# The mixer's input projection taken straight from the graph output, and the second half's token products moved into the first scan

**Profiler page.** How to read it: one execution, slowest core, us unless ns; L and a number is a source line. 1 busy time by engine, 2 the same in 40 slices (tenths; PEclk the granted TensorE clock), 3 DMA queues, 4 the chain that set the end, 5 groups by cost and what they waited for, 6 DMA issues and landing times.

```text
span 605.8 us, 11943 instructions
## 1 busy us (share of the span) xinstructions
PE 505.4 (83%) x4534; PEld 427.4 (71%) x4534; DVE 440.0 (73%) x1439; ACT 267.0 (44%) x753; POOL 151.4 (25%) x136
## 2 busy tenths in 40 slices
PE   1788995999996659969999899899897399988893
PEld 1564653999996648758788788778876367856783
DVE  2356763656566977963897987988887999857577
ACT  3444330040402042144775775865965276445411
POOL 6011004000000320220534533533523161073103
PEclk9989997999999859859999999999998599999957
DMA  8883301500000000000002003000000000000036
GB/s 177 204 184 98 76 1 31 95 1 1 1 1 1 1 0 2 2 0 1 2 2 62 2 1 61 4 1 16 3 1 2 0 2 1 1 2 2 1 80 134
DMA packets 35107, 19.00 MB, mean 31 GB/s; under 512 B 33112, under 2 KB 33560, under 8 KB 35048
## 3 DMA queue, kind: packets, MB, share of 16 engines
q1 hardware_dynamic: 33928, 17.81, 13.6%
q10 hardware_dynamic: 896, 0.20, 0.2%
q0 software_dynamic: 224, 0.19, 0.2%
HBM read 11.32 MB, written 3.21 MB: 24 GB/s over the span
## 4 chain that ended last, share of the span: by engine, by line
PE 57%; DVE 23%; ACT 13%; issue 3%; DMA 2%; SPq 1%; DVEq 0%; ACTq 0%
PE PS L669 8%; ACT XTB L1016 8%; PE PS L643 7%; PE PS L661 7%; PE PS L746 6%; PE PS L719 4%; PE PS L888 4%; ACT UC L972 4%; DVE POS L1357 4%; PE PS L564 3%; PE PS L576 3%; PE PS L757 3%; PE PS L553 2%; DVE UC L1260 2%; PE PS L875 2%
## 5 line engine op out<-in xcount | busy, mean ns | idle before, releaser
L1357 DVE BATCH_NORM_STATS2 POS<-BIG 112x6 f32<-112x64 f32 x672 | 92.9, 211 | 15.4 <-POOL BIG L1187 14.4
L1187 POOL TENSOR_TENSOR BIG<-BIG,XTB 112x512 f32<-112x512 f32 x56 | 71.7, 1280 | 129.1 <-ACT XTB L1016 129.1
L1016 ACT ACTIVATE XTB<-PS,ZT 112x64 f32<-112x64 f32 x448 | 96.1, 396 | 2.9 <-PE PS L669 2.6
L719 PE MATMUL PS<-IDENT,BIG 112*128 112x112 f32 x392 | 58.4, 289 | 39.4 <-DVE BIG L1401 24.1
L972 ACT COPY UC<-PS 128x448 f32<-128x448 f32 x84 | 55.1, 727 | 59.8 <-PE PS L719 59.5
L719 PEld LDWEIGHTS PS<-IDENT,BIG 112*128 112x128 f32 x392 | 44.5, 156 | 51.4 <-DVE BIG L1401 35.3
L669 PE MATMUL PS<-SWD,UC 128*112 128x128 f32 x448 | 68.2, 285 | 1.1 <-ACT XTB L1016 1.1
L961 ACT ACTIVATE UC<-XS,BIAS 128x784 f32<-128x784 f32 x24 | 22.6, 947 | 92.5 <-DVE XS L1322 92.5
L669 PEld LDWEIGHTS PS<-SWD,UC 128*112 128x112 f32 x448 | 53.4, 176 | 8.1 <-ACT XTB L1016 1.7
L888 PEld LDWEIGHTS PS<-R,XS 128*112 128x112 f32 x448 | 49.1, 189 | 6.1 <-issue 5.0
L1147 POOL TENSOR_TENSOR BIG<-BIG,BROW 112x512 f32<-112x512 f32 x14 | 17.2, 1255 | 141.7 <-DVE BIG L1349 141.7
(11 more groups left out here) (186 smaller groups left out, 807.7 us busy)
## 6 DMA issues: line engine op xcount, KB each, us to landing
XS<-in_x SPq DMA_DIRECT2D x16, 588.0 KB
XS<-R SPq DMA_DIRECT2D x8, 448.0 KB, 8.2
out<-BIG SPq DMA_DIRECT2D x16, 196.0 KB, 3.0
POS<-in_pos SPq DMA_DIRECT2D x1, 392.0 KB, 13.9
R<-in_L_ffn_w SPq DMA_DIRECT2D x3, 64.0 KB, 2.2
CM<-in_L_attn_Dm ACTq DMA_DIRECT2D x4, 32.0 KB, 9.7
CM<-in_L_attn_Bm SPq DMA_DIRECT2D x4, 32.0 KB, 11.3
DIG<-in_digit SPq DMA_DIRECT2D x8, 0.7 KB, 4.3
```

The lines of the kernel that those rows point to most:

```text
L719: last = nc.tensor.transpose(PS[:, turn_bank(r, h, k), TT * g:TT * g + TT], T[:, k, 8 * h + 2 * g:8 * h + 2 * g + 2, :], IDENT[0:TT, 0:TT])
L1016: ins = nc.scalar.activation(GEL[:, n % 2, CH * b:CH * b + CH], PS[0:TT, DIRECT_BANK[u], CH * b:CH * b + CH], ACT.Gelu, bias=ZT[:, s % 2, ...
L1187: g_.tensor_tensor(tv, tv, GEL[:, u % 2, :].rearrange("p (b c) -> p b c", b=8), ALU.add).then_inc(gel_used, 1)
L1357: ins = v_.bn_stats(ST[:, h, 8 * k + b, :], src[:, k, 8 * h + b, :])
```

**Timings so far.**

| what | before |
|---|---|
| median of 3 runs | 615.25 us (610.19 to 616.39) |
| profiled execution | 607.76 us, span 605.8 us |
| mean granted TensorE clock | 0.927 of full speed |
| busy TensorE / VectorE / ScalarE / GpSimd | 83% / 73% / 44% / 25% |
| granted clock, 200 to 220, 220 to 230, 260 to 270 us | 0.75, 0.65, 0.50 |
| one block's product of 112 x 512 on TensorE at full clock | 1.13 us |
| one block brought from PSUM by VectorE | 0.69 us |
| statistics of one block / its mean summed / mean taken out | 1.11 / 0.17 / 0.67 us |
| the taps of one half (112 matmuls) standing alone | 5.61 us |
| one block evicted to `UC` by ScalarE | 0.53 us |
| one block's eight GELUs on ScalarE | 1.75 us |

**Task.**

```python
h = relu(agg + b_gcn[2])                    # end of the third graph layer
h = h @ W_out + b_out                       # the tokens, also kept for the residual
...
u = (h - mean(h)) / sqrt(var(h) + 1e-5)     # over the 64 channels
u = u @ Win.T + bin_
for l in range(4):                          # state-space layers, each a scan over the tokens
    y = scan(u, A[l], B[l], C[l]) + u @ D[l].T
    u = layernorm(gelu(y) + u)
u = layernorm(u)
h = h + u @ Wout.T + bout
```

**Modification.** The centring and `W_in` are multiplied into `W_tok` ahead of time (`WTT` by `WCI` into `WL[1]`, and the bias row into `VROW`), since the reciprocal deviation only scales a token. Each block now has two products from the same graph output: one into `RES` as before, and one into `T`, already centred and projected, from a copy of the graph output in time order (`BY_PLACE`, made by ScalarE and GpSimd). The statistics still come from `RES`; they are put in time order by one small matmul with a permutation (`PERM`). `transposes(0, h)` and `win_units` are gone, and the mean is no longer taken out of `RES` at this place. ScalarE adds `b_in` as it evicts the transposes; GpSimd adds it to `T` in blocks (`tokens_biased`), and adds `b_out` to `RES` in steps 1 to 5 instead of during the two first norms. Half 1's products stand in the gaps of `advance(0)`, the taps of half 0 follow their transposes directly, and half 1's transposes stand in blocks 4 to 6 of step 0.

```diff
+FIRST_TURN = [0, 0, 0, 0, 0, 2, 5, 7]
...
+        BY_PLACE = [XTB[:, N * i:N * i + N] for i in range(3)] + [UCP]
...
+            product([(b[0:64, 0:64], CEN[:, 0:64], WIT)], [(WCI, b[0:64, 0:64])], last)
...
+            product([(b[:, 0:64], WTT, WCI)], blocks(lambda s, a: WL[s, 1, s], lambda s: b[s, 0:64]), last)
+            b = bank()
+            product([(b[0:TT, 0:64], BTT, WCI)], [(VROW, b[0:TT, 0:64])], last)
...
+        def placed_copies(eng, copy, h, part):
+
+            if h == 1:
+                eng.wait_ge(tok_mm, UNITS)
+            for g in (2 * part, 2 * part + 1):
+                eng.wait_ge(h_ready, (NG - 1) * NP + HP * h + (2 if part == 0 else g + 1))
+                copy(BY_PLACE[g].rearrange("p (k j c) -> p k c j", j=LC, c=4),
+                     UC[:, HP * h + g, :].rearrange("p (k c j) -> p k c j", j=LC, c=4)).then_inc(placed[part], 1)
...
-            def h1_units(h, k0, k1):
+            def token_units(h, k0, k1):
                 for k in range(k0, k1):
-                    n = h * UNITS + k
...
+                    for w in range(2):
+                        n = h * UNITS + 2 * k + w
+                        pe.wait_ge(h_ready, (NG - 1) * NP + HP * (h + 1))
+                        if n >= 2:
+                            pe.wait_ge(tok_ev, n - 1)
+                        if w == 1 and k == 0:
+                            for done in placed:
+                                pe.wait_ge(done, 2 * h + 2)
+                        for g in range(HP):
+                            tokens = BY_PLACE[g] if w else UC[:, HP * h + g, :]
+                            last = mm(PS[0:TT, n % 2, 128 * g:128 * g + 128], tokens[:, TT * k:TT * k + TT], WL[:, w, :],
+                                      start=True, stop=True)
+                        last.then_inc(tok_mm, 1)
+
+            def by_place(h):
+                if h == 0:
+                    pe.wait_ge(perm_set, 1)
+                pe.wait_ge(rst_set, h + 1)
+                mm(PS[0:TT, root_bank(h), 64:120], PERM, NRM[:, h, 1, :], start=True, stop=True).then_inc(rst_mm, 1)
...
-            def win_units(h):
-                for k in range(NT):
-                    n = h * UNITS + NT + k
-                    evicted(pe, 0, h, k)
-                    pe.wait_ge(tok_ev, n - 1)
-                    token_major(n % 2, h, k, WL[:, 1, :])
-
-            transposes(0, 0)
-            win_units(0)
-            h1_units(1, 0, 2)
+            by_place(0)
             transposes(1, 0)
...
-                for _ in range(IDLE[i]):
+                else:
+                    token_units(1, i, i + 1)
+                for _ in range(IDLE[i] if s > 0 else 0):
...
-            for k in range(2, NT):
-                h1_units(1, k, k + 1)
-                taps(0, 6 * (k - 2), 6 * (k - 1))
+            taps(0, 0, LC)
             advance(0)
-            transposes(0, 1)
-            win_units(1)
-            transposes(1, 1)
...
+                    else:
+                        if k == 4:
+                            by_place(1)
+                        transposes(1, 1, FIRST_TURN[k], FIRST_TURN[k + 1])
                     if not last_step:
-                        feed = FEED if s > 0 else range(0, LC + 1, LC // NT)
-                        taps(s + 1, feed[k], feed[k + 1])
+                        taps(s + 1, FEED[k], FEED[k + 1])
...
+                    if r == 1:
+                        nc.scalar.activation(place, psum, ACT.Identity, bias=BIAS[:, 6:7]).then_inc(uc_ready, 1)
...
             for h in range(2):
-                pool.wait_ge(off_mean, (h + 1) * NT)
-                rv = RES[:, :, 8 * h:8 * h + 8, :]
+                placed_copies(pool, g_.tensor_copy, h, 1)
+
+            def bias_added(j, h, k, t):
+                tv = t[:, k, 8 * h:8 * h + 8, :]
+                return g_.tensor_tensor(tv, tv, BROW[:, j, :].unsqueeze(1).broadcast_to([TT, 8, CH]), ALU.add)
+
+            def tokens_biased(h):
                 for k in range(NT):
-                    ins = g_.tensor_tensor(rv[:, k], rv[:, k], BROW[:, 2, :].unsqueeze(1).broadcast_to([TT, 8, CH]), ALU.add)
-                ins.then_inc(res_b, 1)
+                    pool.wait_ge(tp_mm, turned(1, h) + k + 1)
+                    bias_added(1, h, k, T).then_inc(in_b, 1)
+                pool.wait_ge(in_b, (h + 1) * NT)
...
+                if s < 2:
+                    tokens_biased(h)
...
+                    if 1 <= s and k % 2 == 0 and k < 6 and 3 * (s - 1) + k // 2 < UNITS:
+                        j = 3 * (s - 1) + k // 2
+                        ins = bias_added(2, j // NT, j % NT, RES)
...
+            def token_unit(h, k):
+                n = h * UNITS + 2 * k
                 from_psum(n, h, k, RES, row(0))
+                from_psum(n + 1, h, k, T, VROW.unsqueeze(1).broadcast_to([TT, 8, CH]))
                 dve.wait_ge(tok_ev, n + 1)
                 statistics(0, h, RES, k)
```

More of the change, by code:

```diff
@@ L173, in tower @@
         GRP = sb("GRP", [128, NB])
+        WIT = sb("WIT", [CH, CH])[:, :]
+        WCI = sb("WCI", [CH, CH])[:, :]
+        WTT = sb("WTT", [CH, 128])[:, :]
+        BTT = sb("BTT", [CH, TT])[:, :]
+        VROW = sb("VROW", [TT, CH])[:, :]
+        PERM = sb("PERM", [TT, TT])[:, :]
+        UCP = sb("UCP", [128, N])[:, :]
+        BY_PLACE = [XTB[:, N * i:N * i + N] for i in range(3)] + [UCP]
         BITS = PS[:, 7, 8:9].bitcast(I32)
@@ L240, in tower @@
         off_mean = sem("off_mean")
+        in_b = sem("in_b")
+        placed = [sem("placed_a"), sem("placed_p")]
+        rst_set = sem("rst_set")
+        rst_mm = sem("rst_mm")
+        perm_set = sem("perm_set")
         res_b = sem("res_b")
@@ L290, in build_prep @@
             product([(b[:, 64 * j:64 * j + 64], WIO[:, j, :], IDENT[0:64, 0:64]) for j in range(2)],
-                    blocks(lambda s, a: WL[s, 1, s], lambda s: b[s, 0:64]) + [(WOT, b[0:64, 64:128])], -1)
+                    [(WIT, b[0:64, 0:64]), (WOT, b[0:64, 64:128])], -1)
             level()
@@ L353, in build_prep @@
                 last = len(prep) - 1
+            b = bank()
+            product([(b[0:64, 64 * a:64 * a + 64], WL[0:64, 0, 0:64], IDENT[0:64, 0:64]) for a in range(2)],
+                    [(WTT, b[0:64, 0:128])], powers)
+            b = bank()
+            product([(b[0:64, 0:TT], BROW[:, 0, :], IDENT[0:TT, 0:TT])], [(BTT, b[0:64, 0:TT])], powers)
+            level()
+            last = len(prep) - 1
+            b = bank()
+            product([(b[:, 0:64], WTT, WCI)], blocks(lambda s, a: WL[s, 1, s], lambda s: b[s, 0:64]), last)
+            b = bank()
+            product([(b[0:TT, 0:64], BTT, WCI)], [(VROW, b[0:TT, 0:64])], last)
+            level()
         halves = [slice(0, 64), slice(64, 128)]
@@ L381, in tower @@
                 (WG[s, :, s], w_gcn.rearrange("l c m -> c l m")), (BIAS[s, 1:4], b_gcn.rearrange("l c -> c l")),
-                (WL[s, 0, s], w_tok), (BIAS[s, 9:10], wr),
+                (WL[s, 0, s], w_tok), (BIAS[s, 9:10], wr), (BIAS[s, 6:7], b_in.unsqueeze(1)),
             ]
@@ L395, in time_order @@
             psum = source[:, 0:HP * TT]
-            if r == 0:
-                return (place.rearrange("p g (j c) -> p g c j", c=4),
-                        psum.rearrange("p (g c j) -> p g c j", g=HP, j=LC))
             if r == NL + 1:
@@ L404, in turned @@
         def turned(r, h):
-            if r < 2:
-                return (2 * h + r) * NT
+            if r == 1:
+                return h * NT
             q, h = ORDER.get((r - 1, h), (r - 1, h))
-            return (q + 1) * UNITS + h * NT
+            return q * UNITS + h * NT
         def turn_bank(r, h, k):
@@ L473, in embedded_from, with root_bank @@
                 eng.wait_ge(emb_mm[side], 2 * (p + 1))
+        def root_bank(h):
+            return 1 if h == 0 else 6
+        def placed_copies(eng, copy, h, part):
[5 more added lines that the diff above has]
+                     UC[:, HP * h + g, :].rearrange("p (k c j) -> p k c j", j=LC, c=4)).then_inc(placed[part], 1)
         @block.sync
@@ L593, in _ @@
                     pe.wait_ge(zeroed, 2)
+                if e == len(level_end) - 2:
+                    pe.wait_ge(wts_in, 16 * len(wts_loads))
+                    pe.wait_ge(late_in, 16 * len(late_loads))
                 prepare(e)
@@ L685, in last_aggregates @@
                 for i in range(HP):
-                    h1_units(0, min(3 * i, NT), min(3 * i + 3, NT))
+                    token_units(0, min(3 * i, NT), min(3 * i + 3, NT))
                     aggregate(NG - 1, sparse, HP + i, HP + i + 1)
@@ L704, in transposes @@
                     n = turned(r, h) + k
[L705 to L708, removed]
+                    normed(pe, r - 1, h, k)
                     if r >= 5 and h == 1:
@@ L743, in taps @@
                             pe.wait_ge(zt_ev, s)
+                        else:
+                            pe.wait_ge(agg_sc, NG * NP)
                     for a, rows in enumerate(halves):
@@ L799, in direct @@
```

(66 more changed lines are left out.)

4 lines of the change are left out of this document (removed).

**Outcome.** The kernel now needs 3.9% less time.

The changed kernel took 591.43 us (median of four runs, 587.80 to 596.99) against 615.82 us for the kernel before in the same runs (610.19 to 620.79). The ratio is 0.961 with a 95% interval of 0.951 to 0.972, so the kernel is faster by 3 to 5%. A second set of four runs gave 585.46 us against 615.32 us, ratio 0.956 (0.945 to 0.967). Medians and ranges are over all executions of a kernel; ratios and their intervals leave out those that fell into a slower state with a lower granted clock.

The account below looks back on a forecast made before the run. No engine was the limit, but a chain from norm through transposes and product to scan, once per half. First GELU 34 us earlier, less step 0's give-back, put step 1 24 us earlier: 592 us, range 584 to 602.

Parts of the forecast that it names:

- The ladder of half 0: Small VectorE instructions ahead of half 0's scaling: 9.9 us beside GpSimd's bias, 3.1 us with GpSimd idle; about 6.8 us less.
- Half 0's lost transposes and product, and a later token phase: Half 0 loses its first transposes (8 us) and W_in product (9.8 us); its token phase ends 2 to 3 us later.
- The first scan with half 1's products: First scan carries half 1's seven double blocks at 2.8 us each, about 21 us; first GELU 34 us earlier.
- Step 0 gives part back: Taps wait behind step 0's GELUs and half 1's evictions; some 30 us to step 1 instead of 21.
- The b_out additions in the steps: GpSimd's additions, 1.23 us each, can hold the GELUs of steps 1 to 5 a little, 1 us in all.
- The case for a slower kernel: 14 b_out and seven b_in additions in the GELU chain return 26 us, giving 617 us; chance of slower 0.02.

**Why the prediction was right.**

The forecast was 592 us and the kernel took 591.4 us; four more executions gave a median of 585.5 us, so it is in part luck that the first median lies 0.6 us from the forecast. **The main cause of the gain is shown: each half no longer makes a second trip (first transposes, input product, eviction, transposes again) between its norm and its taps.** Left out alone in the kernel before, the trip took 17.3 us off the 205.6 us of the stretch from the start of the graph layers to step 1's first GELU. Second is the ladder of small VectorE instructions that no longer runs beside GpSimd's additions: with the additions alone moved into the later steps, the stretch lost 10.5 us. Both together took 28.8 us off; the whole change takes 26.1 and 26.7 us off in its two profiles, so its second products and its new order cost 2 to 3 us on balance. So the trip is worth 17.3 us alone and 18.3 us on top of the additions, more than they are in either order. In the changed kernel the two stand closer: half 0's additions put back there cost 11.1 to 11.7 us, and half 1's were not put back. The ranking is read from the stretch, one profile for each kernel; the whole times of the two part kernels (595.16 to 602.71 us and 596.61 to 613.16 us) do not separate them.

- **The ladder of half 0.** Forecast: from 9.9 us to 3.1, 6.8 us less. Measured: 6.8 us less with the additions alone moved, and 6.2 us in the changed kernel, where the small permutation product stands behind it. Right. What it missed is that this ladder is worth more in the changed kernel: with half 0's additions put back there, the stretch was 11.1 to 11.7 us longer. The ladder itself was 7.0 us of that, and the transposes behind it ran at half clock (7.9 us instead of 6.2 from the scaling to the taps); the taps took 8.4 us, against 7.3 and 5.6 us in the two profiles of the changed kernel.
- **Half 0's lost transposes and product, and a later token phase.** Forecast: token phase 2 to 3 us longer, taps done 15 us behind the scaling (213 to 228 us). Measured: 3.1 us longer, and 13.6 and 12.0 us from the scaling to the first copy of the scan. The mechanism was right, the size 1.4 to 3 us too long.
- **The first scan with half 1's products.** Forecast: 2.8 us for each of seven gaps, "about 21 us" (seven times 2.8 is 19.6), and with the last small steps 24 us from the end of the taps to the first GELU, which comes 34 us earlier. A gap took 2.4 us (scan rounds at 235.97, 238.41 and 240.84 us): products and scan round fill TensorE without a wait. From the first copy of the scan to the first GELU it took 21.0 us in both profiles, and the GELU came 37.0 and 38.7 us earlier, counted from the start of the graph layers (147.79 and 146.09 us instead of 184.82). The term was sized about 3 us too long. With the products put between the taps and the scan instead, the stretch was 4.0 us longer: that is all that this order earns by step 1.
- **Step 0 gives part back.** Forecast: 30 us to step 1 instead of 21. Measured: 31.7 and 32.9 us instead of 20.8. The mechanism held; the taps were mis-sized, 7.27 us at a granted clock of 0.77 in both profiles, not 5.6 us. Why the clock is lower there is open: with half 1's products ahead of the scan, the same taps stand behind the same short pieces of TensorE work among the GELUs and took 5.61 us at 1.00.
- **The b_out additions in the steps.** Forecast: 1 us in all. Measured: none; the steps stay 23.4 us apart in the kernel before, in the changed one, and with the additions alone moved, and there everything behind step 1's first GELU took 299.13 us instead of 299.11.
- **What was not in the sum.** The stretch gained 2.1 to 2.7 us more than the 24 us forecast. Against that, the added products of the preparation, which the forecast put at nothing, delay the graph layers: by 2.0 to 4.2 us in the executions with full clock between 60 and 80 us, by 0.3 to 0.9 us in those with 0.66. A size too small and a term left out thus met near the forecast time. In the first profile of the changed kernel the graph layers also began 4.5 us later than in the second, with a clock of 0.66 between 60 and 80 us; since the same window shows 0.66 in a kernel with the old preparation and 1.00 in the second profile of the changed kernel, it is not the change's.

The case for a slower kernel, with all additions standing in the chain of the GELUs (26 us back), did not come: the steps kept their 23.4 us, so GpSimd had room between the GELU blocks.

**What to carry to other kernels.**

Where a norm stands before a linear layer, the matrix can be applied ahead of the statistics, since the deviation only scales a row; what is saved is the time between the statistics and the next stage. In the kernel before, half 1 spent 8.6 us there on the product (270.60 to 279.23 us) and 4.3 us on the second transposes (to 283.48 us), and 12.0 us of these 12.9 came when the trip was left out. Before counting such a saving in full, look at who is next in line: on half 0's side only 5.7 of the expected 12 us came, because half 1's tokens then waited for ScalarE's ReLU and for 17.2 us of VectorE work on their blocks. Where a chain of short VectorE instructions on SBUF operands is on the critical path, keep GpSimd's elementwise work away from it; moved into the steps, the same fourteen additions cost nothing. And compare stages, not only whole times: the last 80 matmuls of this program took 8.66 us in one profile and 15.19 us in another, at a granted clock of 0.93 and 0.50, with no change to them.

**What the runs showed of the hardware.**

Some VectorE instructions of 0.2 us took about as long as the GpSimd instruction beside them, others kept their time. In the changed kernel GpSimd's b_in additions of half 1 run from 272.89 to 281.5 us, over the end of the statistics and over step 0's ladder. The timeline there:

```profile
272.89 8.66 POOL L1203 TENSOR_TENSOR BIG<-BIG,BROW 112x512 f32<-112x512 f32 x7
...
277.97 0.68 DVE L1421 SCALAR_TENSOR_TENSOR BIG<-PS,BIG 112x512 f32<-112x512 f32 x1
...
279.38 1.04 DVE L1446 TENSOR_TENSOR LNS<-POS 112x56 f32<-112x56 f32 x1
...
280.34 0.29 DVE L1447 TENSOR_REDUCE LNS<-POS 112x56 f32<-112x112 f32 x1
...
280.66 0.97 DVE L1448 TENSOR_TENSOR LNS<-LNS 112x56 f32<-112x56 f32 x1
281.55 0.18 DVE L1449 TENSOR_SCALAR LNS<-LNS 112x56 f32<-112x56 f32 x1
```

The subtraction of two SBUF operands (L1446) takes 1.04 us where it takes 0.26 with GpSimd idle, the product (L1448) 0.97 instead of 0.22; the reduction (0.29) and the large instruction with one operand in PSUM (0.68) are not touched, and with GpSimd done the next one is back at 0.18. In the kernel before, seven instructions of the ladder took 1.0 to 1.3 us each beside additions of 1.23 us. Two of the seven have a single tensor operand: the first of them took 1.27 us there and 0.18 us in step 0 with GpSimd idle. The Trainium skill, "GPSIMD Engine Reference", section "1. Specifications", says that GpSimd's SBUF interfaces are shared with VectorE, with "contention with DVE instructions in a 2-port perf mode or with two SBUF inputs"; the rows with two SBUF inputs agree, 1.04 us against 0.26. Which mode the instructions with one tensor operand used, no run here shows.

TensorE's granted clock in half 0's transposes went with the idle time of TensorE before them, in all eight profiles. It was 1.00 (2.4 GHz) after 0.86 to 0.88 us of idle, in the two profiles of the changed kernel and with half 1's products ahead of the scan. It was 0.50 to 0.54, nearly all at the lower level of 1.2 GHz, after 3.07 us with the additions alone moved, 4.45 us with both parts, 7.61 us with half 0's additions put back into the changed kernel, 11.22 us with the trip left out, and 11.23 us before. With the additions put back, the token phase ahead has the same work as in the changed kernel (granted clock 0.86 over it, 0.93 there), so what was changed between these two is the idle time. In the kernel before, shortening the ladder to 3.07 us of idle did not bring the clock back; whether the other work of its token phase has a part in that was not tried.
